# Attention in half pairs, with the probabilities scaled by GpSimd ahead of the turn

### What does this kernel compute?

```python
def _attention(x, W_qkv, W_out, b_out):
    q, k, v = jnp.split(x @ W_qkv, 3, axis=-1)   # each (4, 512, 16, 64)
    attn = jnp.einsum('bqhd,bkhd->bhqk', q, k) * DH ** (-0.5)
    attn = jax.nn.softmax(attn, axis=-1)
    out = jnp.einsum('bhqk,bkhd->bqhd', attn, v).reshape(B, T, INNER)
    return out @ W_out + b_out
mod = jax.nn.silu(c) @ W_mod + b_mod
sh_msa, sc_msa, g_msa, sh_mlp, sc_mlp, g_mlp = jnp.split(mod, 6, axis=-1)
x = x + g_msa * _attention(_modulate(_layernorm(x), sh_msa, sc_msa), W_qkv, W_out, b_out)
x = x + g_mlp * _ff(_modulate(_layernorm(x), sh_mlp, sc_mlp), W1, b1, W2, b2)
```

### Which lines change?

The four steps of a pair (one tile each) become two (two tiles each). In a half pair TensorE makes the scores of both tiles, turns one earlier tile, projects k, multiplies values, turns a second tile and projects q (in the other half v). GpSimd multiplies each tile of exponentials by its reciprocals before it is turned, the buffer of exponentials has four places for two, and the repeated and turned reciprocals are gone; ScalarE copies the output of the values for GpSimd to split. The work of the start is spread over the first 10 pairs, VectorE's low half of a weight part is one instruction for six, the three large weights are split in quarters, and the rows of the gates are made inside the first pair, in the buffer of the turn. The diff, cut to its core; of the longer removed parts, which stand in the kernel above, only the place is shown.

```diff
         h_lo = r2[:, 0, 1, :].rearrange("p (f t) -> p f t", f=FC)
-        r3 = sb("r3", [P, 2, 2, T], F32)
+        r3 = sb("r3", [P, QT, 2, T], F32)
         probs = r3
...
+        FIRST = 10
...
+                hi, lo = (w[:, :, :].rearrange("p c n -> p (c n)")[:, part] for w in (hi, lo))
+                pool.wait_ge(wrest_hi_ready, 4 * i + quarter + 1)
+                nc.gpsimd.tensor_tensor(raw[:, part], raw[:, part], w_scale[:, :].to_broadcast([P, n]), ALU.mult).then_inc(wrest_step, 1)
+                pool.wait_ge(wrest_step, 4 * i + quarter + 2)
+                nc.gpsimd.tensor_tensor(lo, raw[:, part], hi, ALU.subtract).then_inc(wrest_ready, 1)
+            def scale(s, qt):
+                pool.wait_ge(recip_ready, s + 1)
+                nc.gpsimd.tensor_tensor(probs[:, qt, :, :], probs[:, qt, :, :],
+                                        recip[:, qt, :].unsqueeze(2).to_broadcast([P, 2, T]),
+                                        ALU.mult).then_inc(probs_scaled, 1)
+            def split_outputs(n, first):
+                pool.wait_ge(o_copied, n + 1)
+                if first:
+                    pool.wait_ge(wqkv_lo_ready, min(2 * n + 1, PAIRS - 1))
+                nc.gpsimd.tensor_copy(o_hi_of[:, n, :], o_f32[:, :]).then_inc(o_hi_ready, 1)
+                pool.wait_ge(o_hi_ready, n + 1)
+                nc.gpsimd.tensor_tensor(o_lo_of[:, n, :], o_f32[:, :], o_hi_of[:, n, :],
+                                        ALU.subtract).then_inc(o_lo_ready, 1)
             def pair(j, u):
...
+                for hh in range(2):
+                    for x in range(2):
+                        if exists(j):
+                            scale(QT * j + 2 * hh + x, 2 * hh + x)
+                    if hh == 0 and exists(j, back=2):
+                        split_outputs(j - 2, isinstance(j, int) and j < FIRST)
+                    n = 2 * (j - 4) + hh if isinstance(j, int) else -1
+                    if 0 <= n < 12:
+                        wrest_part(n // 4, n % 4)
             over_pairs(pool, pair)
...
                 act.wait_ge(q_made, n + 1)
                 nc.scalar.activation(q_hi[:, u, :], made[:, :], ACT.Copy, scale=1 / WS).then_inc(q_hi_ready, 1)
+            def exps(s, u, qt):
+                act.wait_ge(max_ready, s + 1)
+                for h in range(2):
+                    e = nc.scalar.activation(probs[:, qt, h, :], ps_scores[qt % 2][:, h, :], ACT.Exp,
+                                             bias=neg_max[:, qt % 2, h:h + 1], accum_out=sums[:, u, qt, h:h + 1])
+                e.then_inc(probs_ready, 1)
...
             def pair(j, u):
...
+                for hh in range(2):
+                    a = QT * j + 2 * hh
+                    early = isinstance(j, int) and j < FIRST
+                    spot = 3 * (2 * j + hh) if early else None
+                    turns = exists(j, back=1 - hh)
+                    tu, tq = (1 - u, 2) if hh == 0 else (u, 0)
+                    if early:
+                        start_part(spot)
+                    if exists(j):
+                        exps(a, u, 2 * hh)
+                    if turns:
+                        turn_part(a - 2, tu, tq)
+                    if hh == 0 and exists(j, ahead=1):
                         k_part(j + 1, 1 - u)
-                    if qt == 1 and exists(j, ahead=1):
+                    if early:
+                        start_part(spot + 1)
+                    if exists(j):
+                        exps(a + 1, u, 2 * hh + 1)
+                    if hh == 0 and exists(j, back=2):
+                        act.wait_ge(vals_made, j - 1)
+                        if exists(j, back=3):
+                            act.wait_ge(o_lo_ready, j - 2)
+                        nc.scalar.activation(o_f32[:, :], ps_vals[:, :], ACT.Copy).then_inc(o_copied, 1)
+                    if turns:
+                        turn_part(a - 1, tu, tq + 1)
+                    if hh == 0 and exists(j, ahead=1):
                         q_part(j + 1, 1 - u)
-                    if qt == 3 and exists(j):
+                    if hh == 1 and exists(j):
                         act.wait_ge(v_made, j + 1)
...
                         nc.scalar.activation(v_hi[:, 2 * u:2 * u + 2, :, :],
                                              ps_proj[:, :].rearrange("p (k w m) -> p k w m", k=2, w=2), ACT.Copy,
                                              scale=1 / WS).then_inc(v_hi_ready, 1)
...
+                    if early:
+                        start_part(spot + 2)
             over_pairs(act, pair)
...
             def gate_rows(b):
                 dve.wait_ge(gates_made, b + 1)
-                nc.vector.tensor_tensor(gates[:, b, :, :], ps_scores[b // 2][:, b % 2, :].rearrange("p (g d) -> p g d", g=2),
+                nc.vector.tensor_tensor(gates[:, b, :, :], ps_turn[:, b % 2, :].rearrange("p (g d) -> p g d", g=2),
                                         bmod_rep, ALU.add).then_inc(gates_read, 1)
             def wqkv_part(h0, h1, n):
                 dve.wait_ge(wqkv_hi_ready, n)
...
+                nc.vector.scalar_tensor_tensor(out=wqkv[:, 1, :, h0:h1, :], in0=wqkv_raw[:, :, h0:h1, :], scalar=WS,
+                                               in1=wqkv[:, 0, :, h0:h1, :], op0=ALU.mult,
+                                               op1=ALU.subtract).then_inc(wqkv_lo_ready, 1)
             def modulated_lo(b, c):
                 dve.wait_ge(xnT_hi_ready, b * DC + c + 1)
...
                 lo_of(q_lo[:, u, :], made[:, :], 1 / WS, q_hi[:, u, :], q_lo_ready)
...
+            def start_part(spot):
+                if spot == 1:
+                    moments(2)
+                    statistics(1, B, moments(3))
+                    normalise(1)
+                    dve.wait_ge(small_loaded, 16 * 6)
+                    gate_rows(0)
+                    gate_rows(1)
+                if spot == 2:
+                    gate_rows(2)
+                    gate_rows(3)
+                    normalise(2)
+                    dve.wait_ge(bias_hi_ready, 1)
+                    nc.vector.scalar_tensor_tensor(out=bias_rows[32:33, :, :], in0=bias_raw[32:33, :, :], scalar=WS,
+                                                   in1=bias_hi[32:33, :, :], op0=ALU.mult,
+                                                   op1=ALU.subtract).then_inc(bias_ready, 1)
+                if spot in MOD_SPOTS:
+                    i = MOD_SPOTS.index(spot)
                     modulated_lo(1 + i // DC, i % DC)
...
+                if spot == 4:
+                    normalise(3)
                     columns(1, ps_proj[:, 0:4 * B])
-                if i in WQKV_LO_SLOTS:
-                    n = WQKV_LO_SLOTS.index(i)
+                if spot in WQKV_LO_SPOTS:
+                    n = WQKV_LO_SPOTS.index(spot)
                     wqkv_part(n + 2, n + 3, n + 2)
+            def row_max(s, qt):
+                dve.wait_ge(scores_made, s + 1)
+                nc.vector.tensor_reduce(neg_max[:, qt % 2, :], ps_scores[qt % 2][:, :, :], AX.X, ALU.max,
+                                        negate=True).then_inc(max_ready, 1)
+            def reciprocals(s, u, qt):
+                dve.wait_ge(probs_ready, s + 1)
+                nc.vector.reciprocal(recip[:, qt, :], sums[:, u, qt, :]).then_inc(recip_ready, 1)
+            def turn_part(s, u, qt):
+                for h in range(2):
+                    dve.wait_ge(turn_hi_ready, 2 * s + h + 1)
+                    nc.vector.tensor_tensor(probsT_lo[:, u, h, :, qt * P:(qt + 1) * P],
+                                            ps_turn[:, h, :].rearrange("p (k q) -> p k q", k=KC),
+                                            probsT_hi[:, u, h, :, qt * P:(qt + 1) * P],
+                                            ALU.subtract).then_inc(turn_lo_ready, 1)
             def pair(j, u):
...
+                for hh in range(2):
+                    a = QT * j + 2 * hh
+                    early = isinstance(j, int) and j < FIRST
+                    spot = 3 * (2 * j + hh) if early else None
+                    turns = exists(j, back=1 - hh)
+                    tu, tq = (1 - u, 2) if hh == 0 else (u, 0)
+                    if early:
+                        start_part(spot)
                     if exists(j):
...
+                        row_max(a, 2 * hh)
+                        row_max(a + 1, 2 * hh + 1)
+                        reciprocals(a, u, 2 * hh)
+                    if turns:
+                        turn_part(a - 2, tu, tq)
+                    if hh == 0 and exists(j, ahead=1):
                         k_part(j + 1, 1 - u)
-                    if qt == 1 and exists(j, ahead=1):
+                    if early:
+                        start_part(spot + 1)
+                    if exists(j):
+                        reciprocals(a + 1, u, 2 * hh + 1)
+                    if turns:
+                        turn_part(a - 1, tu, tq + 1)
+                    if hh == 0 and exists(j, ahead=1):
```

(172 more changed lines are left out.)

117 lines of the change are left out of this document (16 added, 101 removed).

### What did one profiled run look like?

The page is one execution under the profiler, slowest core; times in us unless marked ns, Lnnn a source line. Parts: engine busy times, 40 slices in busy tenths (PEclk is TensorE's granted clock), DMA queues, the critical chain, the costliest instruction groups (busy, mean ns, idle before and its releaser), DMA issues.

```text
span 662.0 us, 13633 instructions
## 1 busy us (share of the span) xinstructions
PE 626.4 (95%) x4578; PEld 375.4 (57%) x4578; DVE 517.2 (78%) x853; ACT 456.2 (69%) x1007; POOL 114.9 (17%) x112
## 2 busy tenths in 40 slices
PE   5888786999999999999999999999999999999996
PEld 4454343555555555555555555555555767777755
DVE  6898989888898888888888888888889456454542
ACT  3389764888788888878787887878788234434370
POOL 0003724121112112211121221112112110000000
PEclk9999977999999999999999999999999999999999
DMA  8900000000000000000000000000000300000000
GB/s 263 356 1 1 1 1 0 1 1 0 0 0 0 0 0 0 0 0 0 0 0 0 0 0 0 0 0 0 0 0 1 129 0 1 33 2 32 0 32 33
DMA packets 13765, 14.72 MB, mean 22 GB/s; under 512 B 2984, under 2 KB 12208, under 8 KB 13744
## 3 DMA queue, kind: packets, MB, share of 16 engines
q1 hardware_dynamic: 13744, 14.44, 6.6%
HBM read 12.34 MB, written 2.10 MB: 22 GB/s over the span
## 4 chain that ended last, share of the span: by engine, by line
PE 84%; DVE 7%; ACT 6%; issue 1%; DMA 1%; SPq 1%; ACTq 0%; DVEq 0%
PE ps_turn L887 18%; PE ps_vals L833 14%; PE ps_scores L877 13%; PE ps_proj L765 7%; PE ps_proj L767 7%; PE ps_proj L766 7%; PE ps_scores L766 4%; PE ps_scores L767 4%; PE ps_scores L765 4%; DVE wqkv L574 2%; PE ps_proj L919 2%; ACT r L458 2%; DVE neg_max L641 1%; DMA r<-in_L_cond_W_mod_dram 1%; PE ps_vals L767 1%
## 5 line engine op out<-in xcount | busy, mean ns | idle before, releaser
L458 ACT ACTIVATE r<-ps_scores,neg_max 128x512 f32<-128x512 f32 x256 | 174.0, 693 | 2.9 <-DVE neg_max L641 2.9
L650 DVE TENSOR_TENSOR r<-ps_turn,r 128x512 f16<-128x512 f32 x256 | 164.7, 685 | 8.4 <-ACT r L402 8.3
L641 DVE TENSOR_REDUCE neg_max<-ps_scores 128x2 f32<-128x1024 f32 x128 | 156.2, 1220 | 16.5 <-PE ps_scores L877 16.5
L402 ACT ACTIVATE r<-ps_turn 128x512 f16<-128x512 f32 x256 | 139.4, 599 | 31.5 <-PE ps_turn L887 29.3
L887 PE MATMUL ps_turn<-ident,r 128*128 128x128 f32 x1024 | 141.9, 282 | 8.2 <-DVE r L650 7.8
L887 PEld LDWEIGHTS ps_turn<-ident,r 128*128 128x128 f32 x1024 | 111.0, 142 | 63.7 <-issue 49.2
L877 PE MATMUL ps_scores<-r 64*128 64x512 f16 x768 | 105.8, 381 | 5.8 <-DVE wqkv L574 5.8
L833 PE MATMUL ps_vals<-r,v_hi 128*64 128x512 f16 x512 | 79.7, 391 | 1.8 <-DVE xnT_lo L580 1.8
L342 POOL TENSOR_TENSOR recip_rep<-recip,one 128x512 f32<-128x512 f32 x32 | 33.3, 1040 | 255.6 <-DVE recip L659 255.6
L877 PEld LDWEIGHTS ps_scores<-r 64*128 64x128 f16 x768 | 27.1, 94 | 72.3 <-issue 56.9
L591 DVE SCALAR_TENSOR_TENSOR r<-ps_proj,r 128x512 f16<-128x512 f32 x63 | 43.4, 689 | 19.2 <-ACT r L396 11.9
(11 more groups left out here) (123 smaller groups left out, 956.7 us busy)
## 6 DMA issues: line engine op xcount, KB each, us to landing
r<-in_L_cond_W_qkv_dram SPq DMA_DIRECT2D x2, 1152.0 KB, 11.4
r<-in_x_dram SPq DMA_DIRECT2D x4, 512.0 KB, 7.2
r<-in_L_cond_W_dram SPq DMA_DIRECT2D x2, 1024.0 KB, 13.9
wqkv<-in_x_dram SPq DMA_DIRECT2D x1, 2048.0 KB, 9.1
out_dram<-wqkv SPq DMA_DIRECT2D x8, 256.0 KB, 2.2
r<-in_L_cond_W_mod_dram SPq DMA_DIRECT2D x1, 1024.0 KB, 6.8
r<-in_L_cond_W_out_dram SPq DMA_DIRECT2D x1, 1024.0 KB, 13.8
r<-in_L_cond_W_qkv_dram SPq DMA_DIRECT2D x2, 384.0 KB, 5.4
```

The source lines that it names most:

```text
L402: nc.scalar.activation(probsT_hi[:, u, h, :, qt * P:(qt + 1) * P], ps_turn[:, h, :].rearrange("p (k q) -> p k q", k=KC), ACT.Copy).then_in ...
L458: e = nc.scalar.activation(probs[:, qt % 2, h, :], ps_scores[qt % 2][:, h, :], ACT.Exp, bias=neg_max[:, qt % 2, h:h + 1], accum_out=sums[: ...
L641: nc.vector.tensor_reduce(neg_max[:, qt % 2, :], ps_scores[qt % 2][:, :, :], AX.X, ALU.max, negate=True).then_inc(max_ready, 1)
L650: nc.vector.tensor_tensor(probsT_lo[:, tu, h, :, tq * P:(tq + 1) * P], ps_turn[:, h, :].rearrange("p (k q) -> p k q", k=KC), probsT_hi[:, ...
```

### What were the times without the change?

| what | before |
|---|---|
| time, median of 3 runs (lowest to highest) | 664.45 us (664.31 to 668.84) |
| the profiled execution: its own time, and its span | 664.35 us, 662.0 us |
| TensorE matmuls, busy | 626.4 us, 95% of the span |
| VectorE, busy | 517.2 us, 78% |
| ScalarE, busy | 456.2 us, 69% |
| GpSimd, busy | 114.9 us, 17% |
| share of TensorE in the chain that ended last | 84% |

### What was predicted before the run?

The prediction took a ring of ScalarE and VectorE, 16.1 us a pair, to bound the attention in place of TensorE. Its sum was 664 + 50 - 10 + 5 = 709 us, range 686 to 732.

### What happened to the run time?

The kernel now needs 7.6% more time.

| what | before | after |
|---|---|---|
| time, median | 666.64 us (4 runs, 664.31 to 673.85) | 718.36 us (4 runs, 717.87 to 719.39) |
| ratio after to before, 95% interval | | 1.0758 (1.0668 to 1.0848) |
| the profiled execution: its own time, and its span | 664.35 us, 662.0 us | 719.39 us, 717.6 us |
| TensorE matmuls, busy | 626.4 us, 95% | 620.5 us, 86% |
| VectorE, busy | 517.2 us, 78% | 496.2 us, 69% |

A forecast was written before the change was run, and what follows sets the result against it.

The forecast's parts named there:

- a ring through ScalarE and VectorE: Each half pair: ScalarE's copy of q or v, VectorE's low part and first row maximum, then ScalarE's exponentials; 15.7 us a pair.
- v waits for its projection: End of a half pair: a wait counted, with the late second low part, in some 0.2 us per half.
- The length of a pair: Steady middle of the attention: 16.1 us a pair after the change, 1.6 us over 14.5.
- ScalarE's own work: Steady middle of the attention: ScalarE's work stays at 81.55 us in 100, or 11.8 us a pair.
- twice low part and maximum: VectorE, each half pair: low part of q or v and first row maximum add 2 x (0.69 + 1.22) us a pair.
- what ends late: Each half pair: second low part of the turned tile (0.68 us) outlasts the 0.60 us copy, v waits; some 0.2 us.
- Its product: GpSimd: four products a pair, some 2.1 us each; about 10 us with its splitting fit in its time.
- 50 us on the 32 pairs: Attention: the ring's 1.6 us a pair over 14.5 costs 50 us over 32 pairs.
- some 10 us less where the early pairs were already slow: Early pairs: 10 us taken off the 50 us because these pairs were already slow before the change.
- work of the start: Modulation and weight splits now in the ring, less what single-instruction weight splits give back: net some 5 us more.
- the correction for the early pairs and the start: Early pairs and start: 10 us less for pairs already slow, 5 us more for work of the start.
- The rival of 650 us: Attention: VectorE and ScalarE overlap more, TensorE stays the bound at 14.1 us a pair; faster by over 1% given 0.10.

### Why was the prediction right, and where its terms were off?

**The main cause.** It was said that the new order closes a ring through ScalarE and VectorE, longer than TensorE's work. That is what the runs show. In the changed kernel ScalarE copies q or v, VectorE makes its low part (0.69 us) and the next row maximum (1.22 us), and only then has ScalarE its next instruction: 1.89 and 2.11 us idle in the two halves of a pair, 50.1 us in 200. With ScalarE's copies of the first turned tile of each half pair put back ahead of the exponentials (and VectorE's low part of it ahead of a reciprocal), and all else of the change left in, the kernel took 668.77 us instead of 718.36, level with the kernel before (ratio 1.0021, 0.9975 to 1.0066). With half of the first row maximum of each half pair left out it took 679.86 us, with half of the second 718.03: VectorE's time counts only where it is in the ring. One thing the prediction held only as "v waits for its projection": in the half with v the ring also passes through TensorE, whose turn and projection of v lie between VectorE's low part of a turned tile and ScalarE's copy of v (1.73 us idle of TensorE ahead of that turn, 0.58 us of ScalarE ahead of the copy).

**The length of a pair.** Foreseen were 16.1 us for 14.52; the trace has 16.11. The sum had three terms: ScalarE's own work (11.8 us), twice low part and maximum (3.8 us), and some 0.2 us a half for what ends late. The trace has 11.6 us of work (72.10 us in 100), 4.00 us of waiting for the row maxima (1.89 + 2.11) and 0.58 us for the projection of v. So the ring is the one that was foreseen, and nearly of its size. That the sum meets the measured time to 0.01 us is luck: what ends late came to 0.76 us for 0.4 (0.18 of it in the 4.00 us, and the 0.58 us), and ScalarE's work to 0.2 us less. The 24 pairs in the middle hold 39.9 of the 55.6 us between the two spans; 2.9 of them are two pairs of 17.4 and 17.7 us, which were not foreseen and whose cause stays open.

**GpSimd.** Its product was put at 2.1 us and outside the path. It took 1.89 us, and with it left out the kernel took 717.76 us for 718.36, with the same 50.1 us of ScalarE's waiting.

**The time.** 709 us was predicted and 718.36 measured, inside the range. The prediction put 50 us on the 32 pairs, took "some 10 us less where the early pairs were already slow", and gave 5 us back for work of the start: 45 us in all. The measured times differ by 53.9 us (718.36 for the 664.45 known at the prediction), the spans by 55.6 us. Up to GpSimd's split of the last pair's output it is 50.8 us: 6.6 us up to the fourth split (139.03 for 132.39), 39.9 us up to the 28th, and 4.2 us from there to the 32nd (57.7 for 53.4; 586.31 - 528.63, 535.50 - 482.07). So the 50 us of the pairs came out, and the step that was mis-sized is the correction for the early pairs and the start: a net of 5 us less was foreseen, and the trace shows no less but 0.8 us more. Which of its two parts was off is not known.

Another 4.8 us lie behind the last split (131.3 for 126.5), and no term held them. The traces account for nearly all. The output projection has 284 matmuls behind this point for 257 before; 27 more at 0.11 us from one to the next are an estimated 3.0 us, work that lay ahead of the point before. Counted with the pairs, they make the 50.8 us some 53.8, so the correction was off by 6 to 9 us of the 9.4 us that the forecast missed. And the last 100 matmuls were busy 12.8 us for 11.1, at a granted clock of 0.90 (700 to 717.6 us) where the kernel before had 1.00 (645 to 662 us).

**The other side.** The rival of 650 us had TensorE stay the bound at 14.1 us a pair. Even with the ring opened this was not reached: with the turned copies put back first a pair takes 14.64 us, since once a pair TensorE still waits ahead of a turn for VectorE's low part, which stands behind both row maxima (0.79 us idle in the trace). TensorE is busy 95.28 us in 100 there (300 to 400 us), or 13.9 us a pair for 14.52 before: it has less work, but the wait takes as much as is saved, or more.

### What carries over to other kernels?

When instructions of two in-order engines are regrouped, follow one round: the last instruction of engine one, what engine two makes of it, what engine two must do before engine one's next instruction can start. If nothing that is ready stands first in engine one's list, that stretch is added to every round, however low both busy shares are. Put work whose inputs are old (here the turned copies) ahead of work that waits for the other engine; and when a ring is opened, look for the next before making a second move, since the two moves here (turned copies ahead of the exponentials; row maximum ahead of the low part) were worth 50 and 28 us alone and 37 together. To tell a stretch of a ring from too much work, shorten one instruction and then its neighbour of the same cost: here half a row maximum gave 38.5 us at one place and 0.3 us at the other.

### What did the runs show of the hardware?

GpSimd and VectorE ran side by side in the middle of the changed kernel without slowing each other: with GpSimd 58% busy or, without its product, 12% (300 to 400 us), VectorE's row maximum took 1,215 ns and its low part of a turned tile 686 ns (means, 300 to 500 us). In these, VectorE reads one operand from PSUM, or only PSUM. It is otherwise where both operands lie in SBUF. In the kernel before, six instructions that make one weight part took 1.29 us alone and, for another part, 7.10 us beside GpSimd's weight products. VectorE, before:

```profile
92.15 1.29 DVE L574 SCALAR_TENSOR_TENSOR wqkv<-r,wqkv 128x128 f16<-128x128 f32 x6
...
99.47 7.10 DVE L574 SCALAR_TENSOR_TENSOR wqkv<-r,wqkv 128x128 f16<-128x128 f32 x6
```

GpSimd, before:

```profile
97.95 3.60 POOL L330 TENSOR_TENSOR r<-r,w_scale 128x2048 f32<-128x2048 f32 x1
101.63 4.18 POOL L332 TENSOR_TENSOR w_lo<-r,w_hi 128x2048 f16<-128x2048 f32 x1
```

VectorE's six last from 99.47 to 106.57, and GpSimd's second instruction ends at 105.81. The Trainium skill, page "SBUF — State Buffer", section "Who interferes with whom", says that a VectorE instruction with two inputs from SBUF contends with a GpSimd instruction that reads SBUF, and one with at most one such input does not (outside VectorE's two-port modes). Both sides of this agree with the trace here: 1.29 against 7.10 us for the one, 686 ns in either case for the other. The changed kernel has one instruction for the six and quarters of the weight products; there the part took 0.95 us alone and 1.81 us beside a weight product of GpSimd at the worst. Once it was GpSimd that paid: beside a part of 0.95 us, from 86.40 us on, its subtraction took 1.97 us, where the next ones took 1.16. That this was worth time in either kernel was not measured.
